# Loading three weight matrices by converting transfers on a second queue beside tokens and modulation rows

**Profiler page.** How to read it: one execution, slowest core, us unless ns; L and a number is a source line. 1 busy time by engine, 2 the same in 40 slices (tenths; PEclk the granted TensorE clock), 3 DMA queues, 4 the chain that set the end, 5 groups by cost and what they waited for, 6 DMA issues and landing times.

```text
span 1353.6 us, 17457 instructions; the slowest of 8 cores (1338.8 to 1353.6 us)
## 1 busy us (share of the span) xinstructions
PE 1222.9 (90%) x6408; PEld 575.1 (42%) x6408; DVE 575.9 (43%) x995; ACT 389.6 (29%) x482; POOL 136.0 (10%) x169
## 2 busy tenths in 40 slices
PE   4948977999998999979999986999899989998997
PEld 1424433444444444434444443444344434443443
DVE  0456734447787777455555543113202310231021
ACT  2435852102211211335455431330141014102400
POOL 2200003100000000011121110101100110020001
PEclk9977987999999999989999998999999989999999
DMA  8877749327764565678887789602200320020001
GB/s 273 272 233 219 209 118 286 119 78 241 236 205 170 217 214 213 175 230 272 267 278 272 265 246 281 235 1 94 93 0 1 115 73 1 26 100 32 0 31 62
DMA packets 85523, 218.38 MB, mean 161 GB/s; under 512 B 24224, under 2 KB 32416, under 8 KB 85440
## 3 DMA queue, kind: packets, MB, share of 16 engines
q1 hardware_dynamic: 56400, 170.99, 39.5%
q0 software_dynamic: 12144, 42.09, 8.7%
q10 hardware_dynamic: 16896, 4.20, 1.4%
HBM read 179.49 MB, written 37.75 MB: 160 GB/s over the span
## 4 chain that ended last, share of the span: by engine, by line
PE 70%; DVE 13%; DMA 8%; issue 5%; ACT 2%; SPq 1%; DVEq 0%; POOL 0%; ACTq 0%; POOLq 0%
PE PS L1003 32%; PE PS L1252 17%; PE PS L1296 16%; DMA ST<-wfcT_in 2%; DVE BC L642 2%; DMA R<-wq_in 2%; PE PS L1118 2%; DVE MA L495 2%; DVE amt L593 1%; DVE mcol L713 1%; DVE R L757 1%; DVE bst L526 1%; PE PS L1245 1%; DVE bst L527 1%; PE PS L1282 1%
## 5 line engine op out<-in xcount | busy, mean ns | idle before, releaser
L1003 PE MATMUL PS<-KF,QS 128*128 128x512 bf16 x1024 | 240.9, 387 | 12.5 <-DMA QS<-q_sc 6.4
L1003 PE MATMUL PS<-VT,R 128*128 128x512 bf16 x1024 | 231.4, 382 | 4.6 <-DVE BC L508 3.7
L1252 PE MATMUL PS<-R,KF 128*128 128x512 bf16 x1024 | 228.3, 381 | 0.0
L1296 PE MATMUL PS<-VT,R 128*128 128x512 bf16 x1024 | 226.3, 379 | 0.0
L992 ACT ACTIVATE R<-PS,bfc,qsc 128x512 bf16<-128x512 f32 x128 | 99.4, 778 | 277.4 <-PE PS L1252 277.3
L1003 PEld LDWEIGHTS PS<-KF,QS 128*128 128x128 bf16 x1024 | 100.2, 100 | 128.9 <-issue 23.4
L1003 PEld LDWEIGHTS PS<-VT,R 128*128 128x128 bf16 x1024 | 100.2, 99 | 124.6 <-issue 9.1
L1296 PEld LDWEIGHTS PS<-VT,R 128*128 128x128 bf16 x1024 | 99.5, 98 | 118.7 <-issue 1.0
L1252 PEld LDWEIGHTS PS<-R,KF 128*128 128x128 bf16 x1024 | 98.0, 98 | 122.0 <-issue 9.7
L1003 PE MATMUL PS<-R 128*128 128x512 bf16 x384 | 91.2, 392 | 3.2 <-DVE R L557 3.2
L1003 PE MATMUL PS<-R,BC 128*128 128x512 bf16 x288 | 71.3, 403 | 22.2 <-DVE R L757 13.5
(11 more groups left out here) (131 smaller groups left out, 1052.6 us busy)
## 6 DMA issues: line engine op xcount, KB each, us to landing
ST<-wfcT_in SPq DMA_DIRECT2D x46, 512.0 KB, 7.3
ST<-wpjT_in SPq DMA_DIRECT2D x42, 512.0 KB, 6.8
ST<-wmod_in SPq DMA_DIRECT2D x28, 512.0 KB, 5.3
R<-wpjT_in SPq DMA_DIRECT2D x22, 512.0 KB, 5.3
R<-wmod_in SPq DMA_DIRECT2D x20, 512.0 KB, 7.9
ST<-x_in SPq DMA_DIRECT2D x18, 512.0 KB, 5.9
R<-wfcT_in SPq DMA_DIRECT2D x18, 512.0 KB, 6.9
XR<-x_in POOLq DMA_DIRECT2D x16, 512.0 KB, 5.7
```

The lines of the kernel that those rows point to most:

```text
L1003: return e.matmul(out=out, lhsT=lhsT, rhs=rhs, start=(k == 0), stop=(k == n - 1))
L1252: i_ = e.matmul(out=bank(oc % 8), lhsT=KF[:, o:o + 128], rhs=h2(tb)[:, ic * 512:(ic + 1) * 512], start=False, stop=(ic == 7))
L1296: e.matmul(out=bank(BO + vc), lhsT=hid(hc)[:, tt * 128:(tt + 1) * 128], rhs=VT[:, o:o + 512], start=(hc == 0), stop=False)
```

**Old kernel.**

| what | us |
|---|---|
| median of 3 runs | 1355.88 |
| the profiled execution's own time | 1355.11 |
| its span (slowest of 8 cores, 1338.8 to 1353.6) | 1353.6 |
| TensorE busy | 1222.9 (90%) |
| VectorE busy | 575.9 (43%) |
| ScalarE busy | 389.6 (29%) |
| GpSimd busy | 136.0 (10%) |

**Computes.**

```python
mod = (silu(c) @ wmod).reshape(4, 6, 1, -1)
sa, ca, ga, sb, cb, gb = (mod[:, j] for j in range(6))   # gates bounded away from 0
h = layernorm(x) * (1 + ca) + sa
k, q, v = h @ Wk.T, h @ Wq.T, h @ Wv.T
alpha = softmax(q @ (k @ Wa.T).T)
x = x + ga * (alpha @ (v @ Wb.T))
h = layernorm(x) * (1 + cb) + sb
h = gelu(h @ fake_quant(W_fc).T + b_fc + 2 * (h @ A_fc.T) @ B_fc.T)
x = x + gb * (h @ fake_quant(W_proj).T + b_proj + 2 * (h @ A_proj.T) @ B_proj.T)
```

**Patch.** Wa, Wq and Wk leave the staging ring. GpSimd's queue loads them in twelve transfers of 256 rows (1 MB of float32) that convert to bfloat16 and write the weight tiles directly; the casts on ScalarE and GpSimd go. The ring begins with tokens 0 to 7, followed by the 16 modulation rows, then tokens 8 to 31. VectorE, ScalarE and TensorE now handle tokens 0 to 7 ahead of the weight products: TensorE transposes all eight and waits for their evictions before the first product.

```diff
-for _c in range(8):
-    _stage("wa", _c, "wa", _c + 1, len(LOADS) % 8)
-    _stage("wq", _c, "wq", _c + 1, len(LOADS) % 8)
-for _c in range(8):
-    _stage("wk", _c, "wk", _c + 1, len(LOADS) % 8)
-for _k in range(4):
+for _k in range(8):
     _x(_k)
 for _k in range(16):
     _wm(_k, 8)
-    if _k % 4 == 3:
-        _x(4 + _k // 4)
...
@@ gpsimd
-            for c in range(8):
-                cast("wq", c, wq_sb)
-            for c in range(8):
-                cast("wk", c, wk_sb)
+
+            def weight(dst, w, c0, sem):
+                e.dma_start(out=dst[:, c0 * 1024:(c0 + 2) * 1024].rearrange("p (c f) -> p c f", c=2),
+                            in_=w[c0 * 128:(c0 + 2) * 128, :].rearrange("(c p) f -> p c f", p=128)
+                            ).then_inc(sm[sem], 16)
+            for j in range(4):
+                weight(wa_sb, wa_in, 2 * j, "wa%d" % j)
+                weight(wq_sb, wq_in, 2 * j, "wq%d" % j)
+            for j in range(4):
+                weight(wk_sb, wk_in, 2 * j, "wk")
...
@@ vector
-            for k in range(4):
+            for k in range(8):
                 ln_stats(k)
                 if k >= 1:
                     ln_apply(k - 1)
+            ln_apply(7)
             for j in range(16):
                 mac(j)
-                if j % 4 == 3:
-                    k = 4 + j // 4
-                    ln_stats(k)
-                    ln_apply(k - 1)
                 if j == 13:
                     col_evict(0)
-            ln_apply(7)
             col_evict(1)
             own_block(0)
...
@@ scalar
-            for c in range(8):
-                cast("wa", c, wa_sb)
-            for g in range(16):
-                fold1(g)
             e.wait_ge(sm["kset"], 1)
             std_dev(0)
             std_dev(1)
+            for k in range(8):
+                if k + 2 < 8:
+                    std_dev(k + 2)
+                if k % 2 == 0:
+                    ln_apply(k + 1)
+                keys(k)
+            for g in range(16):
+                fold1(g)
             for g in range(16):
                 fold2(g)
-                if g in (1, 3):
-                    std_dev(2 + g // 2)
-                    ln_apply(g)
-                if g >= 8 and g % 2 == 0:
-                    keys((g - 8) // 2)
-                if g == 10 or g == 14:
-                    std_dev(4 + (g - 10) // 4)
-            ln_apply(5)
-            keys(4)
-            std_dev(6)
-            keys(5)
-            std_dev(7)
-            ln_apply(7)
-            keys(6)
-            keys(7)
...
@@ tensor
+            for k in range(8):
+                tokens(k)
+            e.wait_ge(sm["kfe"], 8)
+
+            def t2(g, c):
...
             for c in range(8):
-                e.wait_ge(sm["wa"], c + 1)
-                e.wait_ge(sm["wq"], c + 1)
+                if c % 2 == 0:
+                    e.wait_ge(sm["wa%d" % (c // 2)], 16)
+                    e.wait_ge(sm["wq%d" % (c // 2)], 16)
                 for g in range(8):
...
-            e.wait_ge(sm["wk"], 8)
+            e.wait_ge(sm["wk"], 16 * 4)
             e.wait_ge(sm["t2a"], 16)
...
-                if g >= 7 and g % 2 == 1 and g < 15:
-                    tokens((g - 7) // 2)
...
-            for k in range(4, 7):
-                if k == 5:
-                    mod_cols(0)
-                tokens(k)
-            tokens(7)
+            mod_cols(0)
             mod_cols(1)
```

More of the change, by code:

```diff
@@ L108 @@
     "ld0", "kset", "silu", "st0", "st1", "st2", "st3", "st4", "st5", "st6", "st7", "st8", "st9",
-    "wa", "wq", "wk", "wv", "wb", "mac", "mpe", "mev", "gbst",
+    "wa0", "wa1", "wa2", "wa3", "wq0", "wq1", "wq2", "wq3", "wk", "wv", "wb", "mac", "mpe", "mev", "gbst",
     "t2mm", "t2a", "mmm", "ma", "vmm", "vev",
@@ L296, in src_of @@
             return wv_in[k]
-        w = {"wa": wa_in, "wq": wq_in, "wk": wk_in, "wb": wbT_in}[kind]
-        return w[k * 128:(k + 1) * 128, :]
+        return wbT_in[k * 128:(k + 1) * 128, :]
     def qstore_sem(k):
@@ L1033, in tokens @@
                 i_.then_inc(sm["xtr"], 1)
-            e.wait_ge(sm["wk"], 8)
+            for k in range(8):
+                tokens(k)
+            e.wait_ge(sm["kfe"], 8)
+            def t2(g, c):
+                kc, h = g // 2, g % 2
+                return mm(bank(g % 8), wa_sb[:, c * 1024 + kc * 128:c * 1024 + (kc + 1) * 128],
+                          wq_sb[:, c * 1024 + h * 512:c * 1024 + (h + 1) * 512], c, 8)
+            for c in range(8):
+                if c % 2 == 0:
+                    e.wait_ge(sm["wa%d" % (c // 2)], 16)
+                    e.wait_ge(sm["wq%d" % (c // 2)], 16)
+                for g in range(8):
+                    i_ = t2(g, c)
+                    if c == 7:
+                        i_.then_inc(sm["t2mm"], 1)
+            for g in range(8, 16):
+                e.wait_ge(sm["t2a"], g - 7)
+                for c in range(8):
+                    i_ = t2(g, c)
+                i_.then_inc(sm["t2mm"], 1)
+            e.wait_ge(sm["wk"], 16 * 4)
             e.wait_ge(sm["t2a"], 16)
```

**Effect.** Slower: a run takes 1.7% more time than it did.

The changed kernel is slower: 1382.24 us, the median of four runs (1374.77 to 1488.81), against 1356.18 us before. The ratio is 1.0167 with a 95% interval of 1.0114 to 1.0221, that is 15 to 30 us. Every time of a start or an end in the rows is counted from the start of the core's span.

What follows compares the result with a forecast made beforehand. The prediction took the first 111 us as bound by DMA bandwidth (332 GB/s, engines 0.99 busy). The query product starts 8 us later, some 2 us come back, so 1356 + 6 = 1362 us, range 1345 to 1382.

Steps and rivals of the forecast that it cites:

- No byte goes away, so both queues end near 81 us: Ahead of the query product: 48 loads of 512 KB, 25.2 MB, take 76 us at 332 GB/s; both queues end near 81.
- Equal shares: Loads ahead of the query product: SyncE's and GpSimd's queues were assumed to split the bandwidth equally, both ending near 81 us.
- counter-case, two thirds of the bandwidth for GpSimd's queue: Early loads: weights land near 62 us, second product ends at 90, query product starts at 101, kernel takes about 1345 us.
- A conversion that is slower than a plain transfer: Weight loads on GpSimd's queue: a conversion running slower than a plain transfer would push the kernel's time up towards 1380 us.
- The second product takes 28 us at full clock: Second weight product on TensorE, which needs all of Wk: about 28 us, so it ends near 109 instead of 81.
- About 10 us from there to the query product: After the second product: column products, two accumulations of 1.3 us and scaling of the first query block, about 10 us.
- Part of the wait ahead of the query product is that of the ring's slots: Ring slots came free late: 53.8 us in sum behind VectorE's normalization, 50.9 us behind ScalarE's.
- Some 2 us come back in the query stage: Query stage: some 2 us may come back, since tokens are waiting there.
- the start of the query product was forecast 8 us later, at 119.5: Query product on TensorE: starts near 119.5 us instead of 111.38, 8 us later.
- the 24 loads of the sum: SyncE's part of the 48 loads of 512 KB, 25.2 MB in all, counted ahead of the query product.
- the sum had +6: Whole kernel: query product 8 us later, some 2 us back in the query stage; 1356 + 6 = 1362 us.

**Why the prediction was right in direction and too small.**

The main cause of the measured outcome is the order of the bytes: Wk, which the second weight product needs whole, lands at 87 us on the core read here, where its last cast began at 47 us before the change, because 13 MB of tokens and modulation rows now travel beside 12.4 MB of weights at the same 318 GB/s. The second product ends at 117 instead of 81, and the attention stage starts 17 us later (205.7 instead of 188.7 on average). Both halves of this were run alone. The new order with plain transfers on a single queue, nothing converted, took 1381.5 us or more. The converting queue with the old order took 0.9985 to 1.0046 of the kernel before. And when the changed kernel held the rows back until Wq had landed, Wk came at 66.7 us, the attention stage started at 191.6, and the time fell from 1375 to 1388 us down to 1366 to 1374 us.

- No byte goes away, so both queues end near 81 us: right in kind. Measured were 25.5 MB from 5 to 85 us, and Wk landed at 83 to 87 us on all cores. The prediction's 332 GB/s was 318.
- Equal shares: right over the whole stretch, 13.04 MB against 12.44 MB read, though GpSimd's queue had the larger share of the engines at first (56.8% until 45 us) and the smaller one later (43.6%). Its counter-case, two thirds of the bandwidth for GpSimd's queue, did not happen. The Trainium skill, "DMA: Bandwidth & Descriptors", section "SWDGE vs HWDGE vs iDMA", says that the two kinds of queue feed different queues inside each DMA engine and that the engine goes round robin between them; the trace agrees, with 13.04 and 12.44 MB over 80 us; why the shares moved in between no run shows.
- A conversion that is slower than a plain transfer: it is not. Read bytes per share of the engines were 0.248 MB converting and 0.247 MB plain.
- The second product takes 28 us at full clock: it took 30.07. TensorE had idled 12.5 us for Wk, and the granted clock was 0.50 from 80 to 90 us, the 1.2 GHz level. Where the modulation rows were held back and TensorE idled only 0.84 us ahead of it, the product took 27.79 us.
- About 10 us from there to the query product: 11.2 (116.94 to 128.16).
- Part of the wait ahead of the query product is that of the ring's slots, 53.8 and 50.9 us: those sums run until 190 us, and up to the query product at 111 us they are 23.9 and 18.9. The sum of the prediction does not use them.
- Some 2 us come back in the query stage: 0.7 did. From the query product to the first score it took 79.2 us, and 79.85 before. Late in that stage ScalarE is full (on core 1 it is busy in all of the 20 us from 160 to 180 before the change, and from 177 to 197 after it), and tokens that lie ready would not shorten that; no run tried it.

The step that failed is a size: the start of the query product was forecast 8 us later, at 119.5, and it came 16.8 us later, at 128.2. Some 6 us of the difference lie in the landing of Wk (87 instead of 81), 2 in the slow start of the second product, 1 in the pieces behind it; all were taken too short in the same direction, and the 2 us given back were mostly not there. Of the 6 us some 3 are the lower rate (25.2 MB at 318 GB/s take 79 us instead of 76). The rest fits with SyncE's queue being ahead of its equal share: from 72.87 us on it issued tokens that lie behind the 24 loads of the sum, while Wk was still on its way. That makes +17 where the sum had +6.

The ratio's interval is 15 to 30 us, its middle 22.6. That middle includes the run of 1388.49 us, in which two cores had a granted clock of 0.77 between 100 and 200 us and reached the attention stage some 15 us behind the others; the forecast had no such term, and why the clock fell there no run shows. The other two runs took 1374.77 and 1375.98 us, 19 to 20 us above 1356.18, and 17 us are what the other six cores lost ahead of the attention stage.

What the prediction didn't see at all changed nothing in the result but would have limited a better version: TensorE now transposes all eight token tiles ahead of the first product, which therefore starts at 42 us and, even where it waited for no load, ended at 71. With the modulation rows held back Wk landed at 56 or at 66.7 us, and the second product began at 72 in both cases. The kernel before started its first product at 11 us.

Left open is why the kernel with the rows held until Wq had landed is still 0.6 to 1.2% slower than before, though its attention stage starts only 3 us later on average, and no later than on the four late cores of the kernel before (191.1 to 192.4 us, and 191.1 to 192.3). Its slowest core took 1364.0 us, the slowest before 1353.6.

**What to carry to other kernels.**

Where the DMA engines are busy all the time, as here, a second queue or a converting transfer brings no byte in sooner: 25.44 MB came in over one queue and 25.5 MB over two in the same 80 us. It decides only whose bytes come first, so give the bandwidth to the operand at the head of the longest chain and hold back what is needed later. Before moving an operand, add up the bytes that will share the engines with it until it lands, and look for the slack behind it: here a product could end 19 us later for nothing, and the next 17 us were paid in full. The sum of a queue's waits for free slots is no price: until 190 us SyncE waited longer for slots in the changed kernel (163 us instead of 137), although its DMA engines had no gap from 5 to 85 us. Read it beside the share of the DMA engines, and in the same stretch on both sides.

**What the runs showed of the hardware.**

A converting transfer from float32 to bfloat16 costs what a plain one costs per byte read: 12.44 MB in 50.2% of the engines' time beside 13.04 MB in 52.7%. A GB/s figure that counts bytes written falls with it (332 to 240) while the engines are as busy. GpSimd issued twelve transfers of 1 MB in 8.8 us (1.65 to 10.4), without waiting for one of them to land.

In the kernel before, and with the converting queue in the old order, the cores reach the attention stage in two groups, at 185.2 to 186.5 us and at 190.3 to 192.3 us. In the changed kernel and with the rows held until Wq, the cores (4 and 5 of the changed kernel aside) lie within 3.6 and 1.3 us of each other. In the profiled run of the kernel before, the late group is also the one with the longer spans (1347.2 to 1353.6 us, and 1338.8 to 1344.0).
